# Value rows of a vision transformer block placed in runs split at a multiple of 16 rows

## The edit

Each run of value rows goes through `value_pieces`. A run of at least 16 rows whose row count has no divisor from 8 to 16 is placed as two transfers: the largest multiple of 16 rows, and the rest. All other runs stay one transfer. The counts that the waits on `v_placed` use follow the new number of transfers. For example, 97 rows become 96 and 1, and 29 rows become 16 and 13.

```diff
+def value_pieces(i):
+
+    out = []
+    for p, half, at, n in token_runs(i):
+        spread = max(k for k in range(1, 17) if n % k == 0)
+        cut = n if spread >= 8 or n < 16 else n - n % 16
+        out.append((p, half, at, cut))
+        if cut < n:
+            out.append((p + cut, half, at + cut, n - cut))
+    return out
...
 def runs_loaded(i, ring):
 
-    return sum(len(token_runs(n)) for n in range(i % ring, i + 1, ring))
+    return sum(len(value_pieces(n)) for n in range(i % ring, i + 1, ring))
...
-                for p, half, at, n in token_runs(i):
+                for p, half, at, n in value_pieces(i):
                     b = (TILE * i + p) // TOKENS
                     sp.dma_start(vaug[at:at + n, b % VRING, half, 0:VROW], vt[p:p + n, i % VSLOT, :])\
                         .then_inc(v_placed[i % VSLOT], 16)
```

## The program it belongs to

```python
h = tok(images, W_lin, b_lin, cls_token)              # 64 x 197 x 192
h = concatenate([broadcast(cls_tok), h], axis=1)      # 64 x 198 x 192
h = h + attn(layernorm(h), w_qkv, w_proj, b_proj)     # softmax over 198 tokens, 12 heads
h = h + ffn(layernorm(h), w_in, g_in, w_out, g_out)   # quantised, silu(gate) * up
```

## Baseline

| | |
|---|---|
| median of three runs | 1224.46 us (1223.08 to 1228.2) |
| span of the profiled execution | 1227.9 us |
| TensorE matmuls busy | 1178.5 us (96%) |
| VectorE, ScalarE, GpSimd busy | 960.1, 870.1, 890.0 us |
| moved by DMA | 129.17 MB, 105 GB/s on average |
| placements of value rows | 226 |

### Its profile

The page is one execution under the profiler, slowest core; times in us unless marked ns, Lnnn a source line. Parts: engine busy times, 40 slices in busy tenths (PEclk is TensorE's granted clock), DMA queues, the critical chain, the costliest instruction groups (busy, mean ns, idle before and its releaser), DMA issues.

```text
span 1227.9 us, 36712 instructions
## 1 busy us (share of the span) xinstructions
PE 1178.5 (96%) x12229; PEld 840.2 (68%) x12229; DVE 960.1 (78%) x2335; ACT 870.1 (71%) x1736; POOL 890.0 (72%) x1605
## 2 busy tenths in 40 slices
PE   6689999999999999999999999999999999999887
PEld 5566776676676677677677677666776776666556
DVE  3455787887888888888888888787788788888686
ACT  1235678777777777777777777876777777777686
POOL 3755687877777777777887777876777778776354
PEclk9899999999999999999999999998999999999799
DMA  8434443443434344334443444344243444322010
GB/s 231 115 90 111 109 112 93 123 118 90 123 90 126 109 117 121 108 108 119 124 108 97 116 111 125 95 116 112 83 118 97 114 118 121 92 71 71 28 49 30
DMA packets 201611, 129.17 MB, mean 105 GB/s; under 512 B 55113, under 2 KB 200724, under 8 KB 201332
## 3 DMA queue, kind: packets, MB, share of 16 engines
q1 hardware_dynamic: 199388, 125.24, 37.5%
q10 hardware_dynamic: 2040, 1.60, 0.5%
HBM read 66.57 MB, written 10.70 MB: 63 GB/s over the span
## 4 chain that ended last, share of the span: by engine, by line
PE 85%; DVE 4%; DMA 4%; ACT 3%; issue 2%; SPq 1%; POOL 1%; ACTq 0%; POOLq 0%; DVEq 0%
PE turn L544 16%; PE score L602 13%; PE turn L624 11%; PE turn L562 11%; PE turn L653 7%; PE score L582 6%; PE turn L611 5%; PE turn L632 4%; DVE nmax L935 3%; PE turn L570 2%; PE turn L671 2%; PE turn L633 2%; DMA qkT<-nmaxT 2%; PE turn L526 2%; PE turn L554 2%
## 5 line engine op out<-in xcount | busy, mean ns | idle before, releaser
L935 DVE TENSOR_REDUCE nmax<-score 99x8 f32<-99x1584 f32 x192 | 347.3, 1809 | 164.1 <-PE score L582 164.0
L753 ACT ACTIVATE prob<-score 99x1584 f32<-99x1584 f32 x192 | 286.5, 1492 | 96.8 <-PE score L602 96.5
L544 PE MATMUL turn<-wlin,xp 128*128 128x192 f32 x1188 | 228.0, 344 | 8.2 <-DMA xp<-in_x 8.2
L544 PEld LDWEIGHTS turn<-wlin,xp 128*128 128x128 f32 x1188 | 199.1, 197 | 18.1 <-issue 8.8
L602 PE MATMUL score<-qkT 32*99 32x198 f32 x3072 | 181.0, 350 | 12.2 <-DVE nmax L935 7.7
L624 PE MATMUL turn<-prob,vaug 99*32 99x198 f32 x3072 | 169.7, 340 | 0.0
L1122 POOL TENSOR_TENSOR yg<-early,gout 128x512 f32<-128x512 f32 x99 | 125.8, 1270 | 49.5 <-ACT yr L817 44.1
L602 PEld LDWEIGHTS score<-qkT 32*99 32x99 f32 x3072 | 117.2, 162 | 55.7 <-issue 39.5
L562 PE MATMUL turn<-wqkv,xT 96*128 96x384 f32 x396 | 152.0, 507 | 0.0
L776 ACT ACTIVATE xiT<-turn 96x256 bf16<-96x256 bf16 x99 | 37.5, 379 | 127.4 <-PE turn L642 127.2
L624 PEld LDWEIGHTS turn<-prob,vaug 99*32 99x32 f32 x3072 | 81.2, 110 | 64.4 <-issue 37.5
(11 more groups left out here) (94 smaller groups left out, 2403.7 us busy)
## 6 DMA issues: line engine op xcount, KB each, us to landing
xp<-in_x SPq DMA_DIRECT2D x63, 588.0 KB, 5.1
qkT<-qkd SPq DMA_DIRECT2D x84, 192.0 KB, 2.5
tab<-joined SPq DMA_DIRECT2D x98, 112.0 KB, 2.6
orec<-rden_kept SPq DMA_DIRECT2D x192, 49.5 KB
out<-h SPq DMA_DIRECT2D x99, 96.0 KB, 2.9
onum<-osb SPq DMA_DIRECT2D x64, 99.0 KB, 2.6
vaug<-vt SPq DMA_DIRECT2D x30, 148.5 KB
onum<-osb SPq DMA_DIRECT2D x64, 49.5 KB, 2.2
```

The costliest lines, as they stand in the source:

```text
L544: last = pe.matmul(turn[:, k, 0:D], xp[:, c, place:place + TILE], wlin[:, c, :], start=(c == 0), stop=(c == KC - 1))
L753: act.activation(prob[:, :, 4 * g:4 * g + 4, :].rearrange("p t r n -> p r t n"), score[0:TT, :, 0:2 * TOKENS].rearrange("p r (t n) -> p r ...
L935: dve.tensor_reduce(nmax[:, b % 2, :, g:HEADS:GROUPS].rearrange("p t r -> p r t"), score[0:TT, :, 0:2 * TOKENS].rearrange("p r (t n) -> p ...
```

## Expected

The prediction took TensorE to bound the kernel, busy for 1178.5 us and 85% of the chain that ended last. Its terms summed as 1224.5 - 5 + 1 = 1220.5 us, with a range of 1211 to 1228 us.

## Measured

The kernel now needs 1.1% less time.

The changed kernel took 1212.93 us (median of 4 executions, 1212.84 to 1214.27) against 1226.24 us of the kernel before (4 executions, 1223.08 to 1228.2) on the same chip: ratio 0.9892, 95% interval 0.9858 to 0.9925, so 1.1% faster. The profiled executions have spans of 1227.9 and 1211.0 us, 16.9 us apart.

A forecast was written before the change was run, and what follows sets the result against it.

The forecast's parts named there:

- The cause: At the maxima's transfer: it waits behind a run of value rows on one DMA engine; TensorE awaited it 7.2 and 4.4 us.
- The size of one placement: On the DMA engines: 97 rows, 149 KB, hold one engine about 9 us; after the split 96 rows take about 0.6 us.
- The term of 5 us given back: At TensorE's waits for the maxima's transfer, 7.2 us at weight loads and 4.4 at matmuls: 5 us are given back.
- The cost of 1 us from 84 more issues: On SyncE's queue: up to 66 us more of issue, of which about 1 us should reach TensorE.
- the way to a slower kernel that was named: Extra issues delay the maxima's transfer 0.79 us in some 15 more images, nothing gained: about 1236 us; slower by over 0.5%: 0.13.
- A part of the wait passing to the producer of the maxima: At TensorE's waits for the maxima: part of the time would pass to the wait for their producer; no separate size given.
- The range and the chances: Whole kernel: 1211 to 1228 us; 0.36 faster by over 0.5%, 0.51 within 0.5%, 0.13 slower by over 0.5%.

## Looking back

### Why the prediction was right in its direction and too small in its gain

- *The cause.* The prediction said that a run of value rows whose row count has no divisor up to 16 but 1 goes to one DMA engine, that the small transfer of the scores' maxima waits behind it, and that TensorE waits for the maxima. That held, and is the main cause of the gain: in the kernel before, one of the four landings of the maxima came 9.2 us after issue, 0.19 us behind 128 value rows on one engine, and TensorE idled 1.66 us. It waited so three times at its matmuls (1.93, 1.66 and 0.86 us), each time behind a tile whose two runs both have such a row count; after the change it did not. With only the six runs of three tiles split, the kernel took 1218.3 us against 1229.1 (ratio 0.9929) and TensorE's wait for the maxima at matmuls fell to 0.9 us; with all others split and these six left whole, it took 1222.3 us (ratio 0.9971, interval 0.9937 to 1.0005) and the wait was 4.4 us as before. With as many transfers that were not spread over more engines, the wait was 3.9 us.
- *The size of one placement.* The prediction put 97 rows at 9 us, from the mean rate of the queue. One engine moved 67 rows in 4.2 us, so 97 take about 6 us, an estimate; the landings 8 to 9 us after issue came about because both runs of a tile, 128 rows together, went to the same engine, which the prediction did not say.
- *The term of 5 us given back* to TensorE was the step that was mis-sized. It counted the idle time alone. Between executions of equal granted clock the kernels without the three waits were 4 to 7 us faster, about as forecast. The whole gain is 12 to 13 us, and what is left, 5 to 9 us, came with a higher granted clock (0.9937 on average against 0.9866), for which the prediction had no term. One way to it is seen in the kernel before: after the wait of 1.66 us 1.2 GHz was granted for most of 12 us, and the pipeline step around it lost 4.8 us beside the 1.7 us of the wait. The Trainium skill, page "TensorE: Matmul & The Clock Gate", section "HAM oscillation — how this bites in real kernels", tells of a kernel whose TensorE waits 3 to 5 us for DMA after each short burst of matmuls and starts the next at the lower clock. The trace shows such a loss after a shorter wait, 1.66 us in a stretch that was 99% busy (744.86 of 750 us), and none after the wait of 1.93 us in the same execution.
- *The cost of 1 us from 84 more issues* did not appear. With as many transfers but no spread the kernel was not slower than before (ratio 0.9966, 0.9933 to 0.9999). The issue time of the placements rose by 54 us in the changed kernel (sums of the recorded issues, 175.1 to 228.9), while the queue had time left: ahead of the maxima's transfer it still waited 71.6 us. So the way to a slower kernel that was named, maxima delayed by 0.79 us in some 15 images, did not come about either: they landed 2.00 us after issue on average, against 3.32 before.
- *A part of the wait passing to the producer of the maxima* did not happen: that wait is 7.7 us in both kernels.
- *The range and the chances.* The chances leaned to a change within 0.5%, about 6 us, because the sum gave 4 us. Wait and clock together measured 12 to 13 us. That the 1212.93 us still lie inside the stated range, 1.9 us above its low end, is in part luck, as no term of the sum led there.

What stays open is how much of the clock's part belongs to the change, and by which way. In the first profiled pair the clock was higher after the change in three places: in the first 100 us (0.91 to 0.95), in the 12 us behind the wait, and after 1100 us (0.95 to 1.00); 1.6 and 5.6 of the 16.9 us arose at the start and at the end, where no wait for the maxima stands. The kernel with three tiles split had a mean granted clock of 0.990 without the waits, and the kernel with the other tiles split 0.991 with them, so ten executions don't order the clock by the waits alone. Filling the three waits with useless matmuls raised the clock from 0.987 to 0.993 and the kernel gained 4.3 us, but splitting the other tiles, with the waits kept, raised it from 0.986 to 0.991 and gained 4.9 us by the means. That the waits lower the clock on average is therefore not shown.

### What to carry to other kernels

A transfer's row count decided here over how many DMA engines it went; 61 rows had one landing, and the small urgent transfer behind them paid. Look for the queue's late landings, not at the mean load: the packets of SyncE's queue took 37.5% of the engines' time and still set three waits. Where TensorE is busy throughout, allow in the range for a clock that moves with the change: here it came to 5 to 9 us beside 4 to 7 for the waits. When executions differ in granted clock, compare them at equal clock.

### What was not expected of the hardware

One wait of 1.66 us, in a stretch with almost no idle time, was followed by a halved clock. Waits of 1.25 and 1.15 us at the same place in two other kernels' profiled executions were not, and neither were waits of 1.93 us in the same execution and of 2.46 us in another, so the length of the wait alone did not decide. Issuing slowed as well behind the three pairs of one-engine runs: the maxima's issue took 2.25, 2.03 and 1.25 us instead of 0.60. Behind the same tiles cut into four transfers without a spread it took 0.58 to 0.59 us, although TensorE still waited for the landings.
